# Selective scan: skip term, delta sum and residual to ScalarE and TensorE, one product from GpSimd to VectorE, the others one step later

**Profiler page.** The page is one execution under the profiler, slowest core; times in us unless marked ns, Lnnn a source line. Parts: engine busy times, 40 slices in busy tenths (PEclk is TensorE's granted clock), DMA queues, the critical chain, the costliest instruction groups (busy, mean ns, idle before and its releaser), DMA issues. The chain is left out here.

```text
span 7782.8 us, 60047 instructions
## 1 busy us (share of the span) xinstructions
PE 5045.1 (65%) x14016; PEld 1981.7 (25%) x14016; DVE 5453.0 (70%) x5993; ACT 3045.1 (39%) x4901; POOL 4496.1 (58%) x1873
## 2 busy tenths in 40 slices
PE   0001116677777777777777777777457993999999
PEld 0001115222222222222222222222123441434444
DVE  9998897588888888888888888888602213333333
ACT  0000000556565656565656565656312331311111
POOL 0000000598898888888888988888677755400000
PEclk9996555787787777777777777777678996999999
DMA  3000000444443434443444344434312222143432
GB/s 129 0 0 0 0 0 33 94 93 104 93 104 93 104 93 104 93 103 93 103 93 103 93 104 93 103 93 101 77 26 54 59 63 46 47 137 105 132 113 81
DMA packets 292389, 615.05 MB, mean 79 GB/s; under 512 B 124087, under 2 KB 137915, under 8 KB 288923
## 3 DMA queue, kind: packets, MB, share of 16 engines
q1 hardware_dynamic: 244122, 532.00, 27.6%
q0 software_dynamic: 37632, 40.71, 2.8%
q10 hardware_dynamic: 10368, 39.85, 1.3%
HBM read 226.44 MB, written 117.44 MB: 44 GB/s over the span
## 5 line engine op out<-in xcount | busy, mean ns | idle before, releaser
L765 DVE TENSOR_TENSOR_SCAN hb<-da,carry,hb 128x512 f32<-128x512 f32 x2048 | 2479.4, 1265 | 214.6 <-ACT da L1003 194.1
L648 POOL TENSOR_TENSOR hb<-delta_du_by_state,b_by_state 128x2048 f32<-128x2048 f32 x512 | 2311.2, 4530 | 104.3 <-DMA delta_du_by_state<-delta_du 75.1
L1003 ACT ACTIVATE da<-delta_du_by_state,a_by_state 128x512 f32<-128x512 f32 x2048 | 1380.0, 684 | 1161.7 <-DVE hb L765 1158.5
L878 PE MATMUL psy<-hb,fold 128*32 128x512 f32 x4096 | 738.4, 806 | 1104.0 <-POOL hb L653 793.0
L653 POOL TENSOR_TENSOR hb<-hb,c_by_state 128x2048 f32<-128x2048 f32 x256 | 1155.1, 4512 | 349.7 <-ACT carry L1009 349.7
L615 POOL MEMSET mean_w<- 128x128 f32 x1 | 0.2, 205 | 1347.3 <-POOLq L144 1347.3
L746 DVE TENSOR_TENSOR hb<-hb,c_spread 128x2048 f32<-128x2048 f32 x256 | 579.7, 2264 | 77.2 <-ACT carry L1009 77.2
L1210 POOL DMA_INDIRECT src_rows<-node_src,s_idx x512 | 510.2, 997 | 156.1 <-issue 156.1
L863 PE MATMUL psg<-xn,w_in 128*128 128x512 f32 x1024 | 583.5, 716 | 4.8 <-DVE xn L711 2.7
L1688 POOL DMA_DIRECT2D out<-y_sum x16 | 8.6, 537 | 948.8 <-DVE y_sum L1752 948.8
L1758 DVE TENSOR_TENSOR hid<-hid,f_gates_spread 128x512 f32<-128x512 f32 x256 | 177.0, 692 | 516.9 <-ACT hid L1734 516.9
(11 more groups left out here) (308 smaller groups left out, 7328.7 us busy)
## 6 DMA issues: line engine op xcount, KB each, us to landing
delta_du_by_state<-delta_du SPq DMA_DIRECT2D x2048, 128.0 KB, 2.4
b_by_state<-b_c_rows SPq DMA_DIRECT2D x128, 256.0 KB
early_expert_outputs<-e_y ACTq DMA_DIRECT2D x64, 512.0 KB, 2.7
y_in<-early_expert_outputs SPq DMA_DIRECT2D x16, 2048.0 KB, 15.8
a_dst_at_starts<-zero_rows SPq DMA_DIRECT2D x4, 4096.0 KB, 38.9
x_in<-in_x SPq DMA_DIRECT2D x32, 512.0 KB, 4.0
c_by_state<-b_c_rows SPq DMA_DIRECT2D x128, 128.0 KB
x<-in_x SPq DMA_DIRECT2D x32, 512.0 KB, 3.5
```

The source lines that it names most:

```text
L648: g.tensor_tensor(hb[s % 4][:, :, :], rep[d % 2][:, :, 1, :], bt[par][:, gr:gr + 1, :].to_broadcast([P, QB, T]), ALU.mult).then_inc(dbu_ma ...
L765: v.tensor_tensor_scan(hb[s % 4][:, q, :], da[DA_OF[e]][:, :], hb[s % 4][:, q, :], carry[:, QB * d + q, gr:gr + 1], ALU.mult, ALU.add).the ...
L878: last = mm(psy[LANES * q:LANES * (q + 1), :], fold[:, :], hb[s % 4][:, q, :], start=(gr == 0), stop=(gr == NG - 1))
L1003: f(da[DA_OF[e]][:, :], rep[d % 2][:, q, 0, :], ACT.Exp, scale=a_rep[:, QB * d + q, gr:gr + 1]).then_inc(da_made, 1)
```

**Old kernel.**

| | value |
|---|---|
| time of the profiled execution | 7784.44 us |
| its span | 7782.8 us |
| busy in the span: PE, DVE, ACT, POOL | 5045.1, 5453.0, 3045.1, 4496.1 us |
| busy from 3000 to 3440 us: PE, DVE, ACT, POOL | 316.25, 373.77, 257.88, 385.56 us of 440 |
| granted TensorE clock from 1000 to 5500 us | 0.76 |
| DVE product with C (L746), mean | 2264 ns, 256 times |
| DVE delta add (L730), mean | 687 ns, 4 a chunk |
| DVE skip term (L751), mean | 730 ns, 4 a chunk |
| DVE residual add (L717), mean | 679 ns, 2 a chunk |
| ACT decays (L1003), mean | 684 ns, 2048 times |

**Reference program.**

```python
xz = jnp.einsum('bld,ed->ble', xs, in_proj_w)            # xs = layernorm(x), 512 inner channels
u, res = jnp.split(xz, 2, axis=-1)
u = silu(causal_conv4(u) + conv_b)
dt, Bm, Cm = jnp.split(einsum('bld,ed->ble', u, x_proj_w), [16, 32], axis=-1)
delta = softplus(einsum('blr,dr->bld', dt, dt_proj_w) + dt_proj_b)
deltaA = jnp.exp(delta * A)                               # 16 states per channel
deltaBu = delta * Bm * u
state = deltaA * state + deltaBu                          # over the tokens
y = (state * Cm).sum(states) + u * D                      # u * D is the skip term
y = y * silu(res)
x = x + einsum('ble,de->bld', y, out_proj_w)              # the residual
```

**Patch.** The skip term is no longer added by VectorE when the fold is complete: ScalarE writes `u * skip` into `psy` first (`seed`), and TensorE's folds add to it without a start flag. The sum of softplus's two parts is made by TensorE with an identity matrix onto PSUM (`delta_sum`). The residual is added in the same way, as a first term of the output projection, and ScalarE copies the result. Step 8's product with C moves from GpSimd to VectorE, which has 9 of the 16 then. GpSimd makes the product with C of step s after the product with B of step s+3, where it stood after that of step s+2. The selector table `sel` has one entry for each of the 4 groups now, as step 8's group needs one. Centring moves from the end of VectorE's step 0 to the middle of step 1, and the square on ScalarE from (1, 3) to (2, 0).

```diff
@@ -444,10 +444,14 @@
 
-VEC_MID = {"norm": 2, "x2_1": 3, "norm2": 8, "delta0": 10, "delta1": 11, "delta2": 12, "delta3": 13}
-VEC_END = {"centre": 0, "x2_0": 2, "centre2": 4, "counts": 14}
-
-ACT_AT = {"square": (1, 3), "rstd": (2, 2), "u_out0": (4, 2), "u_out1": (4, 3), "u_out2": (5, 3), "u_out3": (6, 0), "square2": (6, 1),
+BY_VECTOR = sorted([s for s in range(STEPS) if s % 2 == 1] + [8])
+BY_GPSIMD = [s for s in range(STEPS) if s not in BY_VECTOR]
+PE_SUM = {9: 0, 10: 1, 11: 2, 12: 3}
+
+VEC_MID = {"centre": 1, "norm": 2, "norm2": 8, "du0": 10, "du1": 11, "du2": 12, "du3": 13}
+VEC_END = {"centre2": 4, "counts": 14}
+
+ACT_AT = {"square": (2, 0), "rstd": (2, 2), "x2_0": (3, 2), "x2_1": (4, 0), "u_out0": (4, 2), "u_out1": (4, 3), "u_out2": (5, 3), "u_out3": (6, 0), "square2": (6, 1),
           "u_silu01": (7, 1), "leaf": (8, 0), "u_silu23": (8, 1), "rstd2": (8, 3), "dbc_out": (9, 2), "soft0": (10, 0), "h_out": (10, 2),
...
@@ -674,8 +678,8 @@
                             inputs(n, s + 2 - STEPS, b.nxt, b.next_pair)
-                        if s % 2 == 0:
-                            outputs(i, s, b.par)
+                        if s - 1 in BY_GPSIMD:
+                            outputs(i, s - 1, b.par)
                         if 9 <= s < 13:
@@ -709,12 +713,6 @@
                         v.tensor_tensor(xn[:, :, :], xn[:, :, :], psg[SLOT["var"]][:, None, :].to_broadcast([P, CT, T]), ALU.mult).then_inc(normed, 1)
-                    elif name.startswith("x2_"):
-                        c = int(name[-1])
-                        dve.wait_ge(post_full, post_at(l, f"out{c}"))
-                        if c == 0:
-                            dve.wait_ge(xres_loaded, l * 16 + 16)
-                        v.tensor_tensor(x2[:, c, :], psg[SLOT[f"out{c}"]][:, :], x2[:, c, :], ALU.add).then_inc(x2_made, 1)
                     elif name == "centre2":
@@ -723,15 +721,12 @@
                         v.tensor_tensor(xn2[:, :, :], xn2[:, :, :], psg[SLOT["var2"]][:, None, :].to_broadcast([P, CT, T]), ALU.mult).then_inc(normed2, 1)
-                    elif name.startswith("delta"):
+                    elif name.startswith("du"):
                         d = int(name[-1])
-                        ps = psg[SLOT[f"dt{d}"]][:, :]
-                        dve.wait_ge(soft_made, n * 4 + d + 1)
-                        v.tensor_tensor(ps, ps, sq[:, d % 2, :], ALU.add).then_inc(delta_made, 1)
                         dve.wait_ge(delta_made, n * 4 + d + 1)
...
                             dve.wait_ge(rep_loaded[d % 2], i * (2 * REP) + (d // 2 + 1) * REP)
-                        v.tensor_tensor(dd[:, d, 1, :], ps, u[b.nxt][:, d, :], ALU.mult).then_inc(du_made, 1)
+                        v.tensor_tensor(dd[:, d, 1, :], psg[SLOT[f"dt{d}"]][:, :], u[b.nxt][:, d, :], ALU.mult).then_inc(du_made, 1)
                     elif name == "counts":
@@ -742,14 +737,12 @@
                     dve.wait_ge(carried, k * STEPS + (s + 1))
-                    dve.wait_ge(cp_made, k * (STEPS // 2) + (s // 2 + 1))
+                    dve.wait_ge(cp_made, k * len(BY_VECTOR) + (BY_VECTOR.index(s) + 1))
                     v.tensor_tensor(hb[s % 4][:, :, :], hb[s % 4][:, :, :], cp[:, None, :].to_broadcast([P, QB, T]), ALU.mult).then_inc(products_v, 1)
...
                     dve.wait_ge(summed, k * STEPS + (d + 1) * NG)
-                    v.scalar_tensor_tensor(psy[:, :], u[par][:, d, :], skip[:, d:d + 1], psy[:, :], ALU.mult, ALU.add).then_inc(y_made, 1)
-                    dve.wait_ge(y_made, k * DT + (d + 1))
                     dve.wait_ge(res_made, k * DT + (d + 1))
@@ -771,7 +764,7 @@
                             outputs(b.i - 1, STEPS - 1)
-                        elif s % 2 == 0 and s > 0 and b.scan:
+                        elif s - 1 in BY_VECTOR and b.scan:
                             outputs(b.i, s - 1)
@@ -792,6 +785,8 @@
                 pe.wait_ge(const, 17)
+                for k in range(QB):
+                    mm(psy[LANES * k:LANES * (k + 1), :], fold[:, :], w_in[:, 0, 0:T], start=True, stop=True).then_inc(weights_made, 1)
 
@@ -843,7 +838,8 @@
                         pe.wait_ge(gated, l * 4 + 4)
-                        terms = [(w_out[:, c, d * P:(d + 1) * P], sres[b.nxt][:, c, :]) for c in range(DT)]
+                        pe.wait_ge(xres_loaded, l * 16 + 16)
+                        terms = [(ident[:, :], x2[:, d, :])] + [(w_out[:, c, d * P:(d + 1) * P], sres[b.nxt][:, c, :]) for c in range(DT)]
                     elif kind == "mean2":
@@ -863,35 +859,45 @@
 
-                def spread(b, k):
-
-                    mm(cp[:, :], sel[LANES:2 * LANES, k % 2, :], bc[b.par][LANES:2 * LANES, :], start=True, stop=True).then_inc(cp_made, 1)
+                def spread(b, s):
+
+                    mm(cp[:, :], sel[LANES:2 * LANES, s % NG, :], bc[b.par][LANES:2 * LANES, :], start=True, stop=True).then_inc(cp_made, 1)
+
+                def delta_sum(b, d):
+
+                    pe.wait_ge(soft_made, b.i * 4 + (4 + d + 1))
+                    mm(psg[SLOT[f"dt{d}"]][:, :], ident[:, :], sq[:, d % 2, :], start=False, stop=True, skip_group_check=True).then_inc(delta_made, 1)
 
...
                     i = b.i
-                    pe.wait_ge((products_p, products_v)[s % 2], i * (STEPS // 2) + (s // 2 + 1))
-                    if gr == 0 and (d > 0 or not is0(i)):
-                        pe.wait_ge(gated, i * DT + d)
+                    if s in BY_VECTOR:
+                        pe.wait_ge(products_v, i * len(BY_VECTOR) + (BY_VECTOR.index(s) + 1))
+                    else:
+                        pe.wait_ge(products_p, i * len(BY_GPSIMD) + (BY_GPSIMD.index(s) + 1))
+                    if gr == 0:
+                        pe.wait_ge(seeded, i * DT + (d + 1))
                     for q in range(QB):
-                        last = mm(psy[LANES * q:LANES * (q + 1), :], fold[:, :], hb[s % 4][:, q, :], start=(gr == 0), stop=(gr == NG - 1))
+                        last = mm(psy[LANES * q:LANES * (q + 1), :], fold[:, :], hb[s % 4][:, q, :], start=False, stop=(gr == NG - 1), skip_group_check=True)
                     last.then_inc(summed, 1)
...
                         if b.post:
-                            pe.wait_ge(products_v, b.i * (STEPS // 2))
-                        spread(b, 0)
+                            pe.wait_ge(products_v, b.i * len(BY_VECTOR))
+                        spread(b, BY_VECTOR[0])
                     for s in range(STEPS):
+                        if s in PE_SUM and b.pre:
+                            delta_sum(b, PE_SUM[s])
                         for name in b.order:
...
                             total(b, s)
-                            if s % 2 == 1 and s + 2 < STEPS:
-                                spread(b, (s + 2) // 2)
+                            if s in BY_VECTOR[:-1]:
+                                spread(b, BY_VECTOR[BY_VECTOR.index(s) + 1])
                 bodies(pe, run)
...
@@ -965,6 +971,10 @@
                         f(dd[:, d, 0, :], psg[SLOT[f"dt{d}"]][:, :], ACT.Copy).then_inc(copied, 1)
+                    elif name.startswith("x2_"):
+                        c = int(name[-1])
+                        act.wait_ge(post_full, post_at(l, f"out{c}"))
+                        f(x2[:, c, :], psg[SLOT[f"out{c}"]][:, :], ACT.Copy).then_inc(x2_made, 1)
                     elif name == "square2":
@@ -1002,6 +1012,14 @@
 
+                def seed(b, d):
+
+                    if d > 0 or not is0(b.i):
+                        act.wait_ge(gated, b.i * DT + d)
+                    else:
+                        act.wait_ge(weights_made, 2 + CT + QB)
+                    f(psy[:, :], u[b.par][:, d, :], ACT.Copy, scale=skip[:, d:d + 1]).then_inc(seeded, 1)
+
                 def carries(k, s):
@@ -1017,6 +1035,8 @@
                                 carries(b.i, s - 1)
+                            if q == 0 and s % NG == 2 and b.scan:
+                                seed(b, s // NG)
                             for name, at in ACT_AT.items():
```

More of the change, by code:

```diff
@@ L484, in mamba @@
         ident, mean_w = sb("ident", [P, P]), sb("mean_w", [P, P])
-        sel, fold = sb("sel", [2 * LANES, 2, P]), sb("fold", [P, LANES])
+        sel, fold = sb("sel", [2 * LANES, NG, P]), sb("fold", [P, LANES])
         leaf_now = sb("leaf_now", [P, SEARCHES], I32)
@@ L503, in mamba @@
         scanned, carried, products_v, products_p = sem("scanned"), sem("carried"), sem("products_by_vector"), sem("products_by_gpsimd")
-        summed, y_made, gated = sem("summed"), sem("y_made"), sem("gated")
+        summed, seeded, gated = sem("summed"), sem("skip_seeded"), sem("gated")
         x2_made, centred2, squared2, rstd2_made = sem("x2_made"), sem("centred2"), sem("squared2"), sem("rstd2_made")
@@ L592, in run @@
                             wait_alone(sp, dbu_made, i * STEPS, sp_passed)
-                            wait_alone(sp, products_p, i * (STEPS // 2), sp_passed)
```

(7 more changed lines are left out.)

**Predicted.** GpSimd, the fullest engine, was to bound the chunk: 16 x 4.5 + 7 x 4.5 + 9.8 + 9.1, about 122.4 us, plus 3 us gives 125.4 us. Over 32 chunks 138 us less: 7645 us, range 7545 to 7775 us.

**Outcome.** New time over old: 1.0399, so slower.

The kernel after takes 8096.27 us, the median of 4 runs (8093.24 to 8097.76), beside 7784.69 us for the kernel before on the same chip: 1.0399 times the time, 95% interval 1.0381 to 1.0417. It is slower by 4%.

A forecast was written before the change was run, and what follows sets the result against it.

The forecast's parts named there:

- GpSimd is the fullest engine: Mamba part: GpSimd's products and gathers fill about 117.7 us of a 129.7 us chunk, carry waits add 11.2 us.
- The waits for the carry: GpSimd's waits for ScalarE's carry, 11.2 us a chunk; most were to go with its product issued one step later.
- The wait directly behind a product with C: GpSimd's product with B, reusing the same buffer, waits for TensorE's fold: 1.3 us seven times, 9.1 us a chunk.
- I add 3 us: Later folds in TensorE's order delay variance and projections to ScalarE and VectorE: 3 us a chunk.
- A second assumption: On GpSimd, a product issued one step later finds the carry there already; most of 11.2 us a chunk go.
- relieved of about 10 us a chunk: VectorE loses delta adds, skip terms, residual adds and the centring wait, takes one product; about 10 us a chunk go.
- The way to the other side: TensorE's late folds stall ScalarE, scans and GpSimd wait: 2 us a chunk more, 7848 us; slower had chance 0.19.

**Why the prediction was wrong.**

The forecast was 7645 us, faster by 138 us; the kernel took 8096.27 us, 312 us more than before.

**The main cause.** GpSimd's product with C, made one step later, leaves too little time for its fold, as only four buffers go round. Each product with B needs the buffer of four steps earlier, folded. GpSimd spent 26.8 us of each chunk (573.0 us in 3000 us) waiting for folds, where it had waited 0.9 us (21.1 us). With the old place of that product and all else kept as changed, the kernel took 7690.4 us; with the new place alone in the kernel before, 8120.0 us; with the new place and six buffers in place of four, 7662.36 us. The kernel with six buffers leaves out half of the convolution weights and the rows of C to make room; with the same parts left out and the old place it took 7685.33 us, so they don't explain the gap. The first two show that it is the order, the last two that it acts through the buffers.

**What held.** GpSimd is the fullest engine and its sum gives the chunk, before and after: 129.7 us was about 117.7 us of work and 12.2 us of waits, and 140.3 us is about 16 x 4.5 + 7 x 4.5 + 9.8 = 113.3 us of work and 26.8 us of waits. The waits for the carry, 11.2 us a chunk, did go, to nothing, and one product of 4.5 us went. The wait directly behind a product with C was forecast as seven times 1.3 us, 9.1 us; in the chunk from 3007 to 3147 us it was six times, 11.1 us, as gathers stood between the two products once. The 1.3 us came from a fold of 1.06 us, made at the full granted clock, and held for such folds (1.33 us, twice). Three folds ran at a granted clock of 0.50 after TensorE had idled for 6.6 to 8.2 us, took about 1.94 us and left waits of 2.20 us each. Such a fold stood in the trace before too (1.94 us at 3009.07 us, behind 5.14 us of idle time), so this term should have been a range.

**The step that failed** is the term "I add 3 us" for folds that come later in TensorE's order. It took the harm to be in the work of ScalarE and VectorE. In its place stand 15.6 us of further waits of GpSimd itself. TensorE works through its instructions in the order that the kernel gives it: the late product of step 0 let it idle 5.62 us, then came that fold and step 1's variance and output projection, and only then the fold of step 1, although VectorE had made that product 6 us before. So the buffers of the odd steps, whose product with C the change doesn't move, came free late too: four waits, 10.7 us. A fifth buffer, shared out so that only the steps 1, 5, 9 and 13 use theirs again after 4 steps, took away the direct waits: the time fell only to 7942.52 us, and 21.8 us a chunk were still waited, all for the folds of those four odd steps. The last wait, 4.95 us, is for step 8, whose product VectorE makes a step later than GpSimd had; it was ready 3.6 us before its fold started, so this fold too stood behind other TensorE work. With the old place of GpSimd's products a wait of 3.6 us a chunk (85.2 us in 3000 us) remained for folds.

**A second assumption** was that a product issued one step later finds the carry there already, so that most of the 11.2 us go for good. With six buffers, when folds held next to nothing up (1.0 us a chunk), waits for the carry were back, 12.2 us a chunk, and a chunk took 126.2 us; with six buffers and the old place they were 13.7 us. So moving the product removed hardly any of this wait. GpSimd's work is 113.3 us a chunk, so something beside it holds the carries back; that VectorE's scans and ScalarE's decays together set this pace is likely, but no run here shows it. That 126.2 us lies near the 125.4 us of the forecast is chance: the sum had 9.1 + 3 us for folds and nothing for carries, where 1.0 us and 12.2 us were measured. VectorE was to be relieved of about 10 us a chunk. With GpSimd's products in their old place, all the moves and the product less on GpSimd together made the chunk 2.7 us shorter: VectorE's busy time fell from 112.1 to 107.6 us a chunk and its wait at the first centring from 5.0 to 1.9 us, but its waits for decays rose from 6.2 to 8.8 us and 2.3 us of waits for the spread of C were new.

**The way to the other side** named in the forecast, TensorE's late folds holding up variance and projections so that ScalarE stalls, was seen (ScalarE's waits at the first projections rose from 41.9 to 153.2 us, at the rstd from 46.0 to 136.0 us), but as a consequence. With six buffers and the same late folds they fell to 38.5 and 57.7 us. Putting TensorE's pieces ahead of the late folds gained only 24.5 us more with six buffers, so little of the slowdown of 312 us seems to be that route's; with four buffers it was not measured.

A gap that comes back at the same place in each chunk was the sign to read. The Trainium skill, page "Perfetto Trace Analysis", section "Optimization Strategy", says that the same gap repeating on the engine that should be saturated "can mean there isn't enough SBUF/PSUM for the next tile to be allocated". This case agrees: GpSimd waited for folds 236 times in 21.4 chunks, eleven times in each, 573.0 us in 3000 us with four buffers and 23.6 us with six. What the runs add is that the number of buffers was enough for one order of the same work and not for the other.

**What to carry to other kernels.**

A ring of buffers is a distance in steps, and an instruction moved one step later takes one step from whoever frees that buffer; count, for each buffer, the steps between its last reader and its next writer before moving anything on the engine that is both. A late producer also delays what a consumer with a fixed order has queued behind it, so price the neighbours' buffers too, not just the one that moved. Where one fold is timed for a forecast, look for others of the same shape at another granted clock: here they took 1.06 and 1.94 us. And a wait that is gone from one line may only have been covered by another: here the waits for the carry went because a worse wait took their place, and came back as soon as that was gone.
